# First products on GpSimd, chunked low parts, and reshared sums in a gated convolution and expert block

### What is the reference?

```python
kv = jnp.einsum('bhil,bhjl->bijhl', k_, v_)
y = irfft(rfft(kv) * rfft(ssm_kernel))[..., :L]
out = jnp.einsum('bijhl,bhil->bjhl', y + kv * D, q_)
x = x + tanh(g_xattn) * out                      # q is layernorm(x); k and v are both ctx
n = w_norm * rmsnorm(layernorm(x))
sel = top_k(softmax(n @ w_router), 4)            # a place in its expert for each choice, 128 at most
experts = sum_k w_k * (silu(n @ w_gate[e]) * (n @ w_up[e])) @ w_down[e]
sh = silu(n @ sw_gate) * (n @ sw_up) @ sw_down
x = x + tanh(g_ffn) * (layernorm(x) + experts + sigmoid(n @ w_shared_gate) * sh)
```

### What was edited?

GpSimd forms the products of the first chunk too, with the skip terms placed between them. The pairs whose sums GpSimd takes are 4, 6, 7, 9, 10, 12 and 14 in place of 2, 4, 6, 8, 10, 12 and 14. The low part of the shared weights is formed by chunk of hidden channels, the first chunk early, the others behind the counting of choices, and each shared chunk waits for its own. The factors of the residual base have a buffer for each half, and are formed and used later for the first half. ScalarE normalises three of the first four batches in place of two. TensorE starts with 40 transposes of the identity.

```diff
+    WARM = 40
+    OWN_Q = 3
-        on_pool = (2, 4, 6, 8, 10, 12, 14)
+        on_pool = (4, 6, 7, 9, 10, 12, 14)
...
-            sp.wait_ge(split_lo, 4)
+            sp.wait_ge(split_lo, 2 * CH - 1)
             w_load(sp, 0)
             w_load(sp, 1)
...
-            def low_part(i):
+            def low_part(v):
                 pool.wait_ge(split_hi, 1)
-                c, n = divmod(i, 2)
-                f = slice(n * FS, (n + 1) * FS)
-                nc.gpsimd.tensor_tensor(sgu[1][:, c, f], sgu_raw[:, c, f], sgu[0][:, c, f].bitcast(F32),
-                                        ALU.subtract).then_inc(split_lo, 1)
+                m = rows_of(v)
+                starts = (v * P, FS + FS % P + v * P) if m == P else (v * P,)
+                for f0 in starts:
+                    f = slice(f0, f0 + (P if m == P else 2 * m))
+                    nc.gpsimd.tensor_tensor(sgu[1][:, :, f], sgu_raw[:, :, f], sgu[0][:, :, f].bitcast(F32),
+                                            ALU.subtract).then_inc(split_lo, 1)
...
+            pairs(0, 0, (0, 1, 2))
             add_skip(0)
+            pairs(0, 1, (0,))
             add_skip(1)
-            pool.wait_ge(kv0_ready, 3)
-            for hc in range(1, HC):
+            pairs(0, 1, (1, 2))
+            add_skip(2)
+            for hc in range(2, HC):
                 pairs(0, hc, (0, 1, 2))
                 add_skip(hc + 1)
             pool.wait_ge(skip_added, HC + 1)
-            sum_units(2)
+            pairs(1, 0, (0, 1, 2))
             sum_units(4)
-            pairs(1, 0, (0, 1, 2))
             sum_units(6)
             pairs(1, 1, (0, 1, 2))
-            sum_units(8)
+            sum_units(7)
+            sum_units(9)
             pairs(1, 2, (0, 1, 2))
             sum_units(10)
             pairs(1, 3, (0, 1, 2))
+            sum_units(12)
             low_part(0)
-            low_part(1)
-            sum_units(12)
-            low_part(2)
-            low_part(3)
             sum_units(14)
             count_choices(0)
+            for v in range(1, CH):
+                low_part(v)
             scale_rows(0)
...
+            diagonal(range(0, 2))
             root(0)
-            diagonal(range(0, 2))
             normalise(0)
...
             logits_out(0)
-            base(0)
             sh_silu(0)
...
+            base(0)
             base(1)
             sh_silu(4)
...
-            product(V, 0, 0, 0, kv0_ready)
-            product(V, 0, 0, 1, kv0_ready)
-            product(V, 0, 0, 2, kv0_ready)
             transposed_out()
...
-                    if k == 3:
-                        gains(0)
...
             sh_mul(0)
+            gains(0)
             add_out(2)
...
             pe.wait_ge(consts, 6)
+            for n in range(WARM):
+                T.transpose(PREP[3][:, 0:P], ident[:], ident[:])
...
+                if v < CH:
+                    pe.wait_ge(split_lo, min(2 * v + 2, 2 * CH - 1))
                 if v == 0:
                     pe.wait_ge(t_out, 1 + NB)
-                    pe.wait_ge(split_lo, 4)
```

More of the change, by code:

```diff
@@ L72, in build @@
         rv = sb("rv", [P, 2, QB])
-        z_bias, b_scale, b_bias, b_gain = (sb(n, [P, QB]) for n in ("z_bias", "b_scale", "b_bias", "b_gain"))
+        z_bias = sb("z_bias", [P, QB])
+        b_scale, b_bias, b_gain = (sb(n, [P, 2, QB]) for n in ("b_scale", "b_bias", "b_gain"))
         z = sb("z", [P, B, D])
@@ L155, in build @@
             "dve_step mv_ready sd_ready rq_ready q_ready q_ready_dve t_in t_out t_out_dve diag_ready skip_added")
-        kv_ready, kv0_ready, unit_done, unit_read, oT_ready, oT_shared, halved, oT_out, x1_ready = sems(
-            "kv_ready kv0_ready unit_done unit_read oT_ready oT_shared halved oT_out x1_ready")
+        kv_ready, unit_done, unit_read, oT_ready, oT_shared, halved, oT_out, x1_ready = sems(
+            "kv_ready unit_done unit_read oT_ready oT_shared halved oT_out x1_ready")
         mv2_ready, rv_got, norm_ready, gain_ready, z_ready, base_ready, xnT_out, xnT_ready, logits_done, arg_ready, ex_ready, half_ready = sems(
@@ L292, in pairs @@
                 for n in parts:
-                    pool.wait_ge(in_ctx[2 if g else 1], 16)
+                    pool.wait_ge(in_ctx[2 if g else min(hc, 1)], 16)
                     if g * HC + hc >= KR:
@@ L413, in normalise @@
                 act.wait_ge(rq_ready, g + 1)
-                for b in range(QB * g, QB * g + (GB if g == 0 else QB)):
+                for b in range(QB * g, QB * g + (OWN_Q if g == 0 else QB)):
                     A(q_sb[:, b], x_sb[:, b], ACT.Identity, bias=nbq[:, b:b + 1], scale=rq[:, b:b + 1]).then_inc(q_ready, 1)
@@ L437, in base @@
                 for j in range(QB):
-                    A(x_sb[:, QB * g + j], x_sb[:, QB * g + j], ACT.Identity, bias=b_bias[:, j:j + 1],
-                      scale=b_scale[:, j:j + 1]).then_inc(base_ready, 1)
+                    A(x_sb[:, QB * g + j], x_sb[:, QB * g + j], ACT.Identity, bias=b_bias[:, g, j:j + 1],
+                      scale=b_scale[:, g, j:j + 1]).then_inc(base_ready, 1)
             def rows_T_out(g, n):
@@ L652, in norms @@
                 dve.wait_ge(mv2_ready, QB * (g + 1))
-                if g:
-                    dve.wait_ge(base_ready, QB * g)
                 step(V.reciprocal(rv[:], rv_sd[:]))
@@ L661, in gains @@
                 gs = slice(QB * g, QB * (g + 1))
-                step(V.tensor_scalar(b_gain[:], rv[:, 0], tanh_g[:, 1:2], None, ALU.mult))
+                step(V.tensor_scalar(b_gain[:, g], rv[:, 0], tanh_g[:, 1:2], None, ALU.mult))
                 settle()
-                V.tensor_scalar(b_scale[:], b_gain[:], 1.0, None, ALU.add).then_inc(gain_ready, 1)
-                V.scalar_tensor_tensor(out=b_bias[:], in0=mv2[:, gs, 0], scalar=-1.0, in1=b_gain[:], op0=ALU.mult,
+                V.tensor_scalar(b_scale[:, g], b_gain[:, g], 1.0, None, ALU.add).then_inc(gain_ready, 1)
+                V.scalar_tensor_tensor(out=b_bias[:, g], in0=mv2[:, gs, 0], scalar=-1.0, in1=b_gain[:, g], op0=ALU.mult,
                                        op1=ALU.mult).then_inc(gain_ready, 1)
@@ L784, in normalise @@
                 dve.wait_ge(rq_ready, 1)
-                for b in range(GB, QB):
+                for b in range(OWN_Q, QB):
                     V.tensor_scalar(q_sb[:, b], x_sb[:, b], rq[:, b:b + 1], nbq[:, b:b + 1], ALU.mult,
@@ L798, in _ @@
             normalise()
-            dve.wait_ge(in_ctx[0], 16)
-            product(V, 0, 0, 0, kv0_ready)
-            product(V, 0, 0, 1, kv0_ready)
-            product(V, 0, 0, 2, kv0_ready)
             transposed_out()
@@ L895, in _ @@
             pe.wait_ge(consts, 6)
+            for n in range(WARM):
+                T.transpose(PREP[3][:, 0:P], ident[:], ident[:])
             def prepare_T(g):
                 if g:
-                    pe.wait_ge(q_ready, GB + QB)
+                    pe.wait_ge(q_ready, OWN_Q + QB)
                 else:
-                    pe.wait_ge(q_ready, GB)
-                    pe.wait_ge(q_ready_dve, GB)
+                    pe.wait_ge(q_ready, OWN_Q)
+                    pe.wait_ge(q_ready_dve, QB - OWN_Q)
                 for lb in range(NB):
@@ L915, in unit @@
                     pe.wait_ge(skip_added, hc + 2)
[L916 to L919, removed]
+                pe.wait_ge(kv_ready, 3 * (g * HC + hc + 1))
                 if v >= 4:
```

### Where does the old version spend its time?

One profiled execution on the slowest core, in us unless ns is written; L12 is line 12 of the kernel. 1 busy time (PEld: TensorE's weight loads), 2 busy tenths in 40 slices (PEclk: granted clock), 3 DMA queues, 4 the chain that ended last, 5 costly groups with the idle time before them and its releaser, 6 DMA issues.

```text
span 206.0 us, 2939 instructions
## 1 busy us (share of the span) xinstructions
PE 180.0 (87%) x888; PEld 139.1 (68%) x888; DVE 117.3 (57%) x298; ACT 81.5 (40%) x193; POOL 126.9 (62%) x140
## 2 busy tenths in 40 slices
PE   0299499978869999989999999899999998999990
PEld 0266376645657887777777777677777776888870
DVE  0858979999997959443253332223333222138895
ACT  2470664009525756013463444244344432811110
POOL 3289999999998252277787777777777435200000
PEclk9999999999999999999999999999999999999998
DMA  5899999800049986033599999989733211299602
GB/s 137 306 405 379 275 303 386 303 14 2 0 148 292 308 293 220 1 93 111 139 296 319 299 308 317 319 262 315 260 104 107 89 39 50 64 339 348 216 0 102
DMA packets 21262, 42.58 MB, mean 207 GB/s; under 512 B 3078, under 2 KB 14283, under 8 KB 21248
## 3 DMA queue, kind: packets, MB, share of 16 engines
q1 hardware_dynamic: 17600, 34.05, 50.1%
q0 software_dynamic: 3072, 8.08, 12.7%
q10 hardware_dynamic: 576, 0.27, 0.6%
HBM read 32.22 MB, written 10.49 MB: 207 GB/s over the span
## 4 chain that ended last, share of the span: by engine, by line
PE 57%; POOL 19%; DVE 13%; DMA 5%; issue 4%; ACT 0%; DVEq 0%; POOLq 0%; ACTq 0%
PE banks L1089 14%; PE banks L1010 12%; PE banks L1110 11%; PE banks L1023 8%; POOL kv L262 6%; POOL sgu_lo L302 4%; DMA y_scratch<-toep,row_to 3%; POOL prod L310 3%; PE banks L1077 3%; DVE x_sb L873 3%; PE banks L1101 3%; PE banks L924 2%; DMA x_sb<-in_x 2%; POOL toep L346 2%; POOL y_scratch L351 2%
## 5 line engine op out<-in xcount | busy, mean ns | idle before, releaser
L351 POOL DMA_INDIRECT y_scratch<-toep,row_to x32 | 33.4, 1044 | 16.5 <-ACT toep L499 9.4
L346 POOL DMA_INDIRECT toep<-z_scratch,row_of x32 | 31.4, 982 | 17.1 <-DVE row_of L715 7.6
L775 DVE TENSOR_TENSOR act_u<-act_g,banks 128x176 f32<-128x176 f32 x32 | 10.8, 338 | 41.7 <-ACT act_g L493 41.7
L924 PE MATMUL banks<-kv,toep 128*128 128x384 f32 x64 | 27.3, 510 | 5.5 <-DVE prod L621 3.9
L1089 PE MATMUL banks<-wgu,xeT 128*128 128x352 f32 x80 | 27.0, 460 | 0.0
L1023 PE MATMUL banks<-sdn,sa 128*128 128x256 f32 (+1 forms) x96 | 23.0, 382 | 0.7 <-DVE sa L760 0.7
L1110 PE MATMUL banks<-wdn,toep 88*128 88x256 f32 x80 | 20.8, 382 | 1.7 <-DVE toep L781 1.0
L499 ACT ACTIVATE toep<-banks 128x256 f32<-128x256 f32 x32 | 12.3, 384 | 24.0 <-PE banks L1110 14.7
L262 POOL TENSOR_TENSOR kv<-ctxT 128x512 f32<-128x512 f32 x21 | 21.3, 1041 | 0.6 <-DVE kv L262 0.6
L781 DVE COPY toep<-banks 88x256 f32<-88x256 f32 x32 | 13.5, 421 | 13.6 <-PE banks L1101 13.6
L1023 PEld LDWEIGHTS banks<-sdn,sa 128*128 128x128 f32 (+1 forms) x96 | 17.8, 189 | 4.1 <-DVE sa L760 1.2
(11 more groups left out here) (130 smaller groups left out, 330.8 us busy)
## 6 DMA issues: line engine op xcount, KB each, us to landing
wgu<-in_w_gate_up SPq DMA_DIRECT2D x10, 704.0 KB
kv<-in_w_gate_up SPq DMA_DIRECT2D x6, 704.0 KB
y_scratch<-xnT SPq DMA_DIRECT2D x1, 4096.0 KB, 25.5
kv<-y_scratch SPq DMA_DIRECT2D x8, 512.0 KB, 7.2
wdn<-in_L_ffn_w_down SPq DMA_DIRECT2D x10, 352.0 KB
kv<-in_L_ffn_w_down SPq DMA_DIRECT2D x6, 352.0 KB
toep<-in_L_xattn_ssm_kernel SPq DMA_DIRECT2D x3, 512.0 KB, 8.9
wgu<-in_sw_gate_up SPq DMA_DIRECT2D x2, 704.0 KB, 10.1
```

Of the source, the lines that this page charges most:

```text
L346: nc.gpsimd.indirect_dma_start(xe[:, e % RX], None, z_dram, bass.IndirectOffsetOnAxis(ap=row_of[:, e:e + 1], axis=0)).then_inc(in_xe[e % R ...
L351: nc.gpsimd.indirect_dma_start(y_dram, bass.IndirectOffsetOnAxis(ap=row_to[:, e:e + 1], axis=0), ye[:, e % RY], None, bounds_check=TOPK * ...
L775: V.tensor_tensor(act_u[:, e % 2], act_g[:, e % 2], bank[e % 2][:, F:2 * F], ALU.mult).then_inc(a_ready, 1)
L924: T.matmul(o, toep[:, h, 0:P], pairs, start=True, stop=False)
```

### How long did it take before?

| what | before |
|---|---|
| median of 3 executions | 210.29 us (208.17 to 211.03) |
| the profiled execution | 207.91 us |
| its span | 206.0 us |
| TensorE busy | 180.0 us (87%) |
| GpSimd busy | 126.9 us (62%) |
| VectorE busy | 117.3 us (57%) |
| ScalarE busy | 81.5 us (40%) |

### What did the forecast say?

Ahead of the shared weights TensorE, VectorE and GpSimd take turns setting the pace; afterwards TensorE is nearly full. Of 3.6 us won, about 1 is left after TensorE's gap between chunks: 209.2 us predicted, range 206.0 to 211.5.

### Did it help?

The kernel now needs 3.3% more time.

The changed kernel takes 216.81 us (median of 4 executions, 215.19 to 217.53), against 209.80 before in the same comparison: a ratio of 1.033 (95% interval 1.023 to 1.043). The profiled execution took 215.19 us, its span is 213.4 (206.0 before).

What follows compares the result with a forecast made beforehand.

Steps and rivals of the forecast that it cites:

- The start: Start of kernel: GpSimd begins products during VectorE's statistics, warm TensorE saves about 0.8 on its first unit; about 2 us.
- the gain is lost again at the first output transposes: First output transposes, before at 37.19: waiting for GpSimd's sum of pair 7, they end near where they did.
- The first shared chunk near 55 us: Shared weights: staged low rows come about 2 us sooner; first chunk, at 58.63 before, starts near 55.
- the one-hot at 58.3: Ahead of the counting of choices: one-hot ready at about 58.3, against 60.27 before.
- the second chunk at 61.0: Second shared chunk: waits for low parts behind counting (about 1.2) and next low part (1.5); 61.0 against about 61.4.
- 3 us idle between: Between the first two shared chunks: TensorE stands idle for some 3 us.
- the 1 that it counted: After the gap between shared chunks: of the 3.6 us won, about 1 us is left.
- From there to the end TensorE is nearly full, and nothing else is removed: From the second shared chunk to the end: TensorE nearly full, no further gain beyond the about 1 us left.
- 214.5 us for them: Expert weights' late loads push second store past gathers, experts start 3 to 5 us late: 214.5 us; slower's chance 0.07.

Runs made afterwards that it cites:

- both edits together: Changed kernel with pairs 4 to 6 loaded ahead of the last low part's wait and the second chunk's low part before the counting: median 210.70 us, ratio 0.994.

### Why was the prediction wrong?

The main cause of the loss lies in the transfers. The loads of expert weights, held back until the last low part (66.25 us instead of 58.52), were still moving when the second store of rows was issued behind them on the same queue. It took 13.8 us to land instead of 8.2, the first gather started at 91.30 us instead of 86.48, and TensorE, idle for 2.31 us, then ran at half clock for most of the next 8 us. With the loads of three of the five pairs, whose buffers were already free, moved ahead of that wait and the first store of rows behind them, and nothing else changed, the kernel took 211.36 us instead of 216.81: 5.4 of the 7.0 us lost. The same delay of the loads put into the kernel before made it 212.86 us instead of 209.85, 3.0 us; no run separates what makes up the difference.

Point by point:

- The start: 2 us were forecast, and VectorE's first multiplication came 0.86 us sooner (13.49 us instead of 14.35). The warm-up did its part (0.81 us where the first two matmuls took 1.60). But the normalised rows reached TensorE at 10.42 us, against 9.08 before, for three small reasons: ScalarE's diagonals now stand ahead of the root and wait for the skip weights that land at 6.80 us, which put the root at 7.49 us instead of 7.00; VectorE's small step behind it took 0.73 us instead of 0.16; and ScalarE's three batches took 1.58 us where two took 1.07.
- That the gain is lost again at the first output transposes, behind the sum of pair 7 on GpSimd: the wait was right, but the transposes started at 38.59 us, 1.40 later than before (37.19), and not at about the same time. What the forecast left out is TensorE's idle time there, 3.28 us, which in some executions is followed by half clock. In a kernel with those three pairs' loads moved ahead and the second shared chunk's low part formed ahead of the counting of choices, giving that sum back to VectorE took the kernel from a median of 210.70 us (207.28 to 211.69) to 206.22 (206.04 to 206.35), the latter on another chip, where the kernel before took the same (209.88 us against 209.85).
- The first shared chunk near 55 us, the one-hot at 58.3 and the second chunk at 61.0, with 3 us idle between: measured 55.52, 58.68, 61.45 and 2.90. The times were right, their price was not. The forecast's own 61.0 against 61.4 left 0.4 us of gain, not the 1 that it counted. And after the gap six matmuls took 2.93 us, where six of the same kind take 1.39 at full clock: 1.54 of the 2.8 us by which the row numbers missed, as they came 1.76 us later than before instead of about 1 us sooner.
- "From there to the end TensorE is nearly full, and nothing else is removed": this is the step that failed. The late loads put a wait for the second store of rows there, and half clock behind it: in the trace the first expert's second layer began 7.6 us later than before, of which the late row numbers account for 1.76 at most. The forecast had seen the late loads and given 214.5 us for them, with experts that start 3 to 5 us late, but at a chance of 0.07. The delay was sized rightly (the first rows reached TensorE 4.2 us late), the chance was not. The measure was in the profile before: the store landed at 74.75 + 8.2 = 82.95 us, 3.5 us ahead of the first gather, and the forecast itself put the loads 7 us later. A wait of some 3 us was the likely case, not the exception.
- The range ended at 211.5; wait and half clock together carried the time past it. TensorE's clock was counted as a gain at the start and nowhere as a cost.

The Trainium skill, "DMA: Bandwidth & Descriptors", section "Two DMAs through the same engine are not ordered", says that descriptors within one queue of a DMA engine start in the order in which they were queued. The runs agree: the 512 KB store landed in 13.8 us with five pairs of weights issued ahead of it from 66.25 us on, and in 3.4 us when three of the pairs had gone earlier. No run issued the store ahead of the loads or on another queue, so whether the order within the queue held it up, or the DMA engines' load as such, is not shown.

TensorE's gap between the first two shared chunks is not the main cause: with it closed and the loads left late, the kernel took 216.66 us.

What stays open: how the 7.0 us split between wait and half clock in the three executions of the changed kernel that were not traced; their mean clocks, 0.955 to 0.963, are below the traced one's 0.971. In the changed kernel's trace it is 4.2 us until the first rows reach TensorE and 3.4 us at the lower clock after that.

### What carries over to other kernels?

When a change moves a wait that gates a batch of prefetches, follow the queue past the prefetches: what is issued behind them, when it lands now, how far ahead of its reader, and by how much the batch moves. Loads whose buffers are already free should not stand behind a wait for one that is not. Work that is shared out to another engine should not end in a sum that TensorE waits for, since an idle stretch can be paid for again at half clock, as those of 2.31 and 2.90 us were here.

### What did the runs show of the hardware?

In the changed kernel's trace the clock fell behind idle stretches of TensorE of 2.31 us (the granted clock 0.50 from 96 to 100 us) and 2.90 us (0.50 from 62 to 64). An idle stretch of 2.64 us ahead of the first shared chunk did not bring it down in the kernel before (1.00 from 56 to 64 us), nor in the same kernel with its loads held back. After an idle time of 3.26 to 3.28 us ahead of the output transposes it fell in two of four traces (0.50 from 40 to 42 us with only the loads moved ahead, and from 38 to 44 with only the second chunk's low part formed early) and stayed full in two (the changed kernel itself, and both edits together). So the length of the idle stretch alone did not decide it here. The Trainium skill, "TensorE: Matmul & The Clock Gate", section "What's actually happening", says that the half rate is the default and that activity releases it; the traces agree, since the clock came back each time with TensorE at work. With the wait ahead of the transposes in place, the loads moved ahead and the low part formed early, executions of one program lay 4.4 us apart, the shortest at a mean clock of 0.996 and the others at 0.974 to 0.981; with that wait cut to 0.43 us they lay 0.3 apart, on another chip, where those of the kernel before lay 3.5 apart.
